# Prefix state of a linear attention from V projections of the prefix, with the first modulation on VectorE, another ternary split and a new order of work

### What is the reference?

```python
mod = (silu(c) @ wmod).reshape(2, 6, 1, 256)         # sa, ca, ga, sb, cb, gb
ga = (2 * (ga >= 0) - 1) * maximum(abs(ga), 0.25)    # gb likewise
h = layernorm(x) * (1 + ca) + sa                     # x: (2, 2048, 256)
q, k, v, g = (h @ W.T + b for each); g = sigmoid(g)  # 16 heads of 16
q, k = elu(rope(q)) + 1, elu(rope(k)) + 1
# over chunks of 64 tokens, S and Z running sums that include the own chunk:
S = S + k.T @ v;  Z = Z + k.sum();  o = g * (q @ S) / (q @ Z + 1e-6)
x = x + ga * (o @ Wo.T + bo)
h = layernorm(x) * (1 + cb) + sb
ternary(w): s = mean(|w|) + 1e-8;  clip(round(w / s), -1, 1) * s
x = x + gb * ((silu(h @ ternary(Wup).T) * (h @ ternary(Wgate).T)) @ ternary(Wdown).T)
```

### What was edited?

- Prefix: V is now projected for every prefix group too, copied by ScalarE with a factor from the valid flags, and K times V is summed in PSUM with small fp32 products. The sum of rows times k, its copy, the V bias row and the last product with the V weights are gone.
- First modulation: VectorE multiplies the transposed weights by a broadcast row of silu(c) and sums, in place of 16 matmuls of one column.
- Ternary split: for all six halves ScalarE takes sign and then magnitude in place (with the sum), and VectorE does one compare times sign.
- The output projection is one fp32 product in place of three float16 ones, with one copy of the attention rows in place of a high and a low part.
- x is laid out so that each group is one contiguous block; the order of the loads and of the calls on all engines is new.

```diff
+HALVES = (("v", 0), ("v", 1), ("v", 2), ("v", PG), ("g", PG), ("v", 3), ("v", 4), ("v", 5), ("v", PG + 1), ("g", PG + 1))
-                sp.dma_start(x_sb[:, tiles(g)], x[:, tiles(g)]).then_inc(x_loaded[g], 16)
+                sp.dma_start(x_sb[:, tiles(g)], x[g].rearrange("p (s d) -> p s d", s=TILES)).then_inc(x_loaded[g], 16)
             def sum_abs(n):
+                act.wait_ge(sign_made, n + 1)
+                nc.scalar.activation(wf_cut[n], wf_cut[n], ACT.Abs, accum_out=abs_sums[:, m, q:q + 1]).then_inc(abs_made, 1)
+            def sign(n):
+                nc.scalar.activation(w3_cut[n], wf_cut[n], ACT.Sign).then_inc(sign_made, 1)
+            def values(g):
...
+                    nc.scalar.activation(v_pre[:, n % 2, :, :, 0:QF], quads(by_tile(VALUE)), ACT.Copy,
+                                         scale=valid_scale[:, TILES * g:TILES * g + 1]).then_inc(half_read, 1)
             def modulation():
+                for j in range(2 * DC):
+                    nc.vector.scalar_tensor_tensor(mod_products[:, j], wmod_t[:, j], 1.0, silu_c[:, DC:DC + D], ALU.mult, ALU.mult,
+                                                   accum_out=mods[:, j:j + 1]).then_inc(mod_sums, 1)
+            def ternary(n):
+                nc.vector.scalar_tensor_tensor(w3_cut[n], wf_cut[n], thr[:, n // 2:n // 2 + 1], w3_cut[n], ALU.is_gt, ALU.mult)\
+                  .then_inc(ternary_made, 1)
             def sum_prefix(g):
-                        last = nc.tensor.matmul(ps_m[:, c], n1[:, TILES * g + s, c * P:(c + 1) * P], k_pre[:, n % 2, s],
+                            last = nc.tensor.matmul(ps_pre[QF * u:QF * (u + 1), h], k_pre[:, n % 2, s, f], v_pre[:, n % 2, s, 2 * h + u],
             def project_output(i, s):
-                    nc.tensor.matmul(ps_y[i][s], o_hi[:, i, c, toks], wo_hi[:, c], start=c == 0, stop=False)
-                    nc.tensor.matmul(ps_y[i][s], o_hi[:, i, c, toks], wo_lo[:, c], start=False, stop=False)
-                    last = nc.tensor.matmul(ps_y[i][s], o_lo[:, i, c, toks], wo_hi[:, c], start=False, stop=c == DC - 1)
+                    last = nc.tensor.matmul(ps_y[i][s], o_t[:, i, c, toks], wo_scaled[:, c], start=c == 0, stop=c == DC - 1)
```

The calls of TensorE from the numerator of the first own group on:

```diff
             numerator(0)
-            sum_kv(1)
-            project_gate(1)
+            project_half("v", 7)
             turn_output(0, 0)
             turn_output(0, 1)
+            sum_kv(1)
             project_output(0, 0)
-            turn_queries(1)
             project_output(0, 1)
+            project_half("g", 7)
+            turn_queries(1)
+            turn_norm(0, 0)
+            turn_norm(0, 1)
             numerator_states(1)
             numerator(1)
+            up_gate(0, 0)
             turn_output(1, 0)
+            up_gate(0, 1)
             turn_output(1, 1)
-            turn_norm(0, 0)
-            turn_norm(0, 1)
             project_output(1, 0)
             project_output(1, 1)
-            up_gate(0, 0)
-            up_gate(0, 1)
+            up_gate(0, 2)
+            up_gate(0, 3)
             turn_norm(1, 0)
             turn_norm(1, 1)
-            up_gate(0, 2)
-            up_gate(0, 3)
+            down(0, 0)
+            down(0, 1)
             up_gate(1, 0)
             up_gate(1, 1)
             up_gate(1, 2)
             up_gate(1, 3)
-            down(0, 0)
-            down(0, 1)
+            down(1, 0)
             down(0, 2)
             down(0, 3)
-            down(1, 0)
             down(1, 1)
```

On VectorE, after the residual of the first own group:

```diff
             residual(0, 1)
-            compare(0)
+            elu_one(9)
+            normalise_second(0, 0)
+            normalise_second(0, 1)
+            ternary(3)
+            modulate(0)
+            modulate_low(0)
             gate_num(1, 0)
             gate_num(1, 1)
             divide(1, 0)
             divide(1, 1)
-            normalise_second(0, 0)
-            clip(3)
-            normalise_second(0, 1)
...
-            modulate(0)
-            modulate_low(0)
```

More of the change, by code:

```diff
@@ L633, in _ @@
             normalise(4)
-            weights_high()
             modulate_first(3)
+            sign(0)
+            sign(1)
             exp(0)
+            values(0)
             modulate_first(4)
+            sum_abs(0)
+            sign(2)
+            values(1)
+            sign(3)
+            exp(1)
+            exp(2)
             normalise(5)
-            value_bias()
+            normalise(6)
+            normalise(7)
             gate_magnitudes()
             modulate_first(5)
-            normalise(6)
-            exp(1)
-            sum_abs(0)
+            values(2)
+            exp(3)
             modulate_first(6)
-            values(0)
-            exp(2)
-            output_high()
+            sign(4)
+            exp(4)
+            sign(5)
+            values(6)
+            modulate_first(7)
             sum_abs(1)
-            exp(3)
             sum_abs(2)
+            gate_tanh(0)
+            exp(5)
             sum_abs(3)
@@ L654, in _ @@
             sum_abs(5)
-            normalise(7)
-            exp(4)
-            modulate_first(7)
-            exp(5)
+            values(3)
+            queries(0)
             exp(6)
-            queries(0)
+            values(4)
             exp(7)
-            gate_tanh(0)
-            prefix_sums()
+            values(5)
             exp(8)
-            values(1)
+            values(7)
+            attention_rows(0, 0)
+            attention_rows(0, 1)
             exp(9)
-            attention_high(0, 0)
-            attention_high(0, 1)
-            ternary(1)
+            queries(1)
             gate_tanh(1)
-            queries(1)
-            load_silu()
-            ternary(2)
-            attention_high(1, 0)
-            attention_high(1, 1)
-            down_gates()
             modulate(0)
-            ternary(3)
             silu(0, 0)
+            attention_rows(1, 0)
             silu(0, 1)
             hidden_high(0, 0)
+            attention_rows(1, 1)
+            hidden_high(0, 1)
+            silu(0, 2)
+            down_gates()
+            silu(0, 3)
             modulate(1)
-            silu(0, 2)
-            silu(0, 3)
+            load_silu()
             silu(1, 0)
-            hidden_high(0, 1)
             hidden_high(0, 2)
-            silu(1, 1)
             hidden_high(0, 3)
             hidden_high(1, 0)
+            silu(1, 1)
             hidden_high(1, 1)
-            ternary(5)
             silu(1, 2)
+            silu(1, 3)
             hidden_high(1, 2)
-            silu(1, 3)
             hidden_high(1, 3)
@@ L978, in _ @@
             tile_stats(2)
+            scale_valid()
             mean_var(1)
+            bias_low()
+            condition()
+            key_weights_low()
+            spread_valid(0)
+            spread_valid(1)
             modulation()
-            spread_shift()
-            key_weights_low()
             tile_stats(3)
-            norm_high(0)
-            spread_condition()
             tile_stats(4)
             mean_var(2)
-            bias_low()
+            norm_high(0)
             norm_high(1)
+            weights_low(0)
             norm_high(2)
+            weights_low(1)
             rotate(0)
+            rotate(1)
+            cut_above(0)
+            norm_high(3)
             tile_stats(5)
+            elu_one(0)
+            rotate(2)
             tile_stats(6)
             mean_var(3)
-            weights_low(0)
-            cut_above(0)
-            weights_low(1)
-            elu_one(0)
-            norm_high(3)
-            norm_high(4)
-            rotate(1)
-            rotate(2)
-            gate_signs()
             cut_above(1)
-            elu_one(1)
-            rotate(3)
             cut_above(2)
+            spread_condition()
             tile_stats(7)
             mean_var(4)
+            norm_high(4)
+            elu_one(1)
             elu_one(2)
+            rotate(3)
+            spread_valid(2)
+            rotate(4)
             cut_above(3)
+            gate_signs()
+            elu_one(3)
+            cut_above(4)
             norm_high(5)
+            output_bias()
+            second_columns()
+            elu_one(4)
             norm_high(6)
-            rotate(4)
-            elu_one(3)
-            value_weights()
             rotate(5)
-            cut_above(4)
-            add_abs()
-            second_columns()
-            scales()
-            elu_one(4)
-            clip(1)
+            rotate(6)
+            spread_valid(3)
             norm_high(7)
-            rotate(6)
             elu_one(5)
             rotate(7)
-            output_bias()
+            spread_valid(4)
+            add_abs()
+            scales()
+            ternary(0)
+            spread_valid(5)
             mask_state(0, 0)
+            ternary(1)
             mask_state(0, 1)
@@ L1033, in _ @@
             elu_one(7)
+            mask_prefix()
             rotate(9)
-            clip(2)
-            mask_prefix()
-            elu_one(8)
             gate_num(0, 0)
```

(43 more changed lines are left out.)

394 lines of the change are left out of this document (152 added, 242 removed).

### Where does the old version spend its time?

One profiled execution on the slowest core, in us unless ns is written; L12 is line 12 of the kernel. 1 busy time (PEld: TensorE's weight loads), 2 busy tenths in 40 slices (PEclk: granted clock), 3 DMA queues, 4 the chain that ended last, 5 costly groups with the idle time before them and its releaser, 6 DMA issues.

```text
span 105.5 us, 2109 instructions; the slowest of 8 cores (101.6 to 105.5 us)
## 1 busy us (share of the span) xinstructions
PE 85.4 (81%) x780; PEld 71.1 (67%) x780; DVE 76.7 (73%) x182; ACT 60.0 (57%) x106; POOL 67.0 (64%) x74
## 2 busy tenths in 40 slices
PE   0019996789999999499999999733599999999970
PEld 0019994487499988287888788622476988878850
DVE  0404859999988999796398568799999997522741
ACT  4030995399959899670453255791274555596200
POOL 7140503999879589609588994989372230999930
PEclk9999999999999999975999999999557999999997
DMA  3899999899981000000000000000000000000022
GB/s 81 198 278 179 193 365 411 256 318 336 364 289 56 3 0 6 0 0 0 0 0 3 6 0 6 0 0 0 0 0 9 0 0 0 0 0 6 0 98 101
DMA packets 5246, 9.40 MB, mean 89 GB/s; under 512 B 370, under 2 KB 2802, under 8 KB 5236
## 3 DMA queue, kind: packets, MB, share of 16 engines
q1 hardware_dynamic: 5236, 9.27, 29.1%
HBM read 8.74 MB, written 0.52 MB: 88 GB/s over the span
## 4 chain that ended last, share of the span: by engine, by line
PE 39%; DVE 31%; DMA 10%; POOL 7%; issue 5%; ACT 3%; SPq 3%; DVEq 0%; ACTq 0%
DMA x_sb<-in_x 10%; PE bank L1218 8%; PE bank L1351 5%; PE bank L1352 5%; DVE stats L705 3%; PE bank L1370 3%; PE bank L1372 3%; DVE neg L743 2%; DVE rot L734 2%; POOL n_lo L367 2%; DVE neg L736 2%; DVE k_pre L756 2%; PE bank L1143 2%; DVE n_hi L719 2%; PE bank L1173 2%
## 5 line engine op out<-in xcount | busy, mean ns | idle before, releaser
L1173 PE MATMUL bank<-wa_hi,n_hi 128*128 128x256 f16 x56 | 15.3, 273 | 0.8 <-POOL n_lo L367 0.5
L1177 PE MATMUL bank<-wa_hi,n_lo 128*128 128x256 f16 x56 | 15.3, 272 | 0.0
L1175 PE MATMUL bank<-wa_lo,n_hi 128*128 128x256 f16 x56 | 15.3, 272 | 0.0
L361 POOL TENSOR_TENSOR rot<-rot,neg 128x512 f32<-128x512 f32 x10 | 13.7, 1383 | 2.0 <-DVE neg L736 2.0
L1351 PE MATMUL bank<-n_hi,w 128*128 128x256 f16 x64 | 14.4, 276 | 0.3 <-issue 0.2
L1352 PE MATMUL bank<-n_lo,w 128*128 128x256 f16 x64 | 14.4, 275 | 0.0
L351 POOL TENSOR_TENSOR rstd<-var_s,minus_half 128x4 f32<-128x4 f32 (+1 forms) x5 | 6.6, 1322 | 11.7 <-DVE var_s L714 11.6
L1218 PE MATMUL bank<-k_pre,n 128*128 128x256 f32 x48 | 12.7, 420 | 0.0
L413 POOL TENSOR_TENSOR hid_lo<-n 128x512 f16<-128x512 f32 x7 | 8.3, 1217 | 6.2 <-ACT n L615 6.2
L584 ACT ACTIVATE n<-x_sb,offset,rstd 128x256 f32<-128x256 f32 x16 | 8.5, 591 | 5.9 <-POOL offset L355 5.9
L367 POOL TENSOR_TENSOR n_lo<-o,n_hi 128x512 f16<-128x512 f32 x7 | 8.2, 1191 | 5.2 <-DVE n_hi L719 5.2
(11 more groups left out here) (144 smaller groups left out, 226.1 us busy)
## 6 DMA issues: line engine op xcount, KB each, us to landing
x_sb<-in_x SPq DMA_DIRECT2D x8, 256.0 KB, 9.0
wmod<-in_w_mod_b SPq DMA_DIRECT2D x1, 1024.0 KB, 9.8
wf<-in_w_up SPq DMA_DIRECT2D x1, 1024.0 KB, 12.8
wf<-in_w_gate SPq DMA_DIRECT2D x1, 1024.0 KB, 15.0
wf<-in_w_down SPq DMA_DIRECT2D x1, 1024.0 KB, 16.5
wa<-in_w_vqg SPq DMA_DIRECT2D x1, 768.0 KB, 11.7
wmod<-in_w_mod_a SPq DMA_DIRECT2D x1, 512.0 KB, 5.8
wa<-in_w_k SPq DMA_DIRECT2D x1, 256.0 KB, 7.8
```

What stands on the lines that cost most here:

```text
L361: nc.gpsimd.tensor_tensor(pairs(rot[:, u % 2]), pairs(rot[:, u % 2]), pairs(neg[:, u % 2])[:, :, ::-1], ALU.add)\
L1173: nc.tensor.matmul(dst[:, s], n1_hi[:, g, c, toks], wa_hi[:, c, cols], start=s == 0 and c == 0, stop=False, skip_group_check=True)
L1175: nc.tensor.matmul(dst[:, s], n1_hi[:, g, c, toks], wa_lo[:, c, cols], start=False, stop=False, skip_group_check=True)
L1177: nc.tensor.matmul(dst[:, s], n1_lo[:, g, c, toks], wa_hi[:, c, cols], start=False, stop=False, skip_group_check=True)
```

### What were the times without the change?

| what | value |
|---|---|
| time, median of 3 runs | 107.76 us (106.89 to 107.88) |
| profiled execution: its own time, span | 107.24 us, 105.5 us |
| busy in the span: PE, DVE, ACT, POOL | 85.4, 76.7, 60.0, 67.0 us |
| ACT busy in 25 to 35 us and 35 to 45 us of the span | 8.53 and 8.61 of 10 us |
| DVE busy in the same two stretches | 9.16 and 8.97 of 10 us |
| POOL subtraction for the ternary split, L403, x4 | 9.5 us busy, 2385 ns each |
| ACT copy of one group's V projection, L561 | 594 ns each |
| ACT sign of one weight half, L520, x4 | 1053 ns each |
| last matmul piece in the chain of waits | at 101.51 us, 0.12 us |
| DMA into x_sb in the chain of waits | 10.07 us, from 4.18 us |

### What happened to the run time?

Change in run time: -4.9%.

The changed kernel takes 101.56 us (median of 4 runs, 101.17 to 102.22) against 107.33 us for the kernel before on the same chip: a ratio of 0.951, 95% interval 0.947 to 0.955. The profiled execution took 102.22 us by its own time, with a span of 100.4 us on its slowest core. In a later comparison, on another chip, the ratio was 0.955 (0.947 to 0.962).

The account below looks back on a forecast made before the run. It took data waits to bound the kernel to about 15 us, then VectorE and TensorE together up to the first numerator. Gains 4.3 - 2 + 1.5, about 3.8 us, gave 104 us, with 100 to 108.3 us in 8 of 10 cases.

Parts of the forecast that it names:

- other work that moves in: Behind the first numerator: about 2 us of the second group's work moves in among the first group's products.
- The term for the order: Behind the first numerator: normalising, one ternary split and modulation follow directly, so up products start at about 75.5 us, 4.3 us sooner.
- The term for the clock: Behind the first numerator: with less idle time before the products, some 1.5 us of low TensorE clock come back.
- The term for the middle: Prefix: TensorE's work hardly shrinks; V projections (9.2 us) and small products (2.3 us) replace 10.4 us of products: a draw.
- The start: First modulation: it waits for a later load, which the cheaper start of the chain about repays.
- The way to the other side: In the middle: ScalarE's added work delays K and Q's exp chain by 5 us, time 109 us; chance of slower 0.15.

### Why the prediction's range held, and which of its terms were wrong

The measured 101.56 us lies in the forecast range of 100 to 108.3 us, 2.4 us below the 104 us named as likeliest. Its sum was 4.3 us for the order of work less 2 us of other work that moves in, and 1.5 us for the clock: 3.8 us. The profiles show 4.25 us less 1.82 us, nothing for the clock where the sum put it, and 2.62 us ahead of the first numerator that the sum didn't have: 5.05 us between the profiled executions, 5.8 us between the medians. That the sum came as near as it did is in part luck, since the 1.5 us stood in for gains that it had put at nothing.

**The main cause.** The first up product of the feed-forward part starts 6.87 us sooner, at 72.94 us in place of 79.81, and TensorE is busy from there to the last down product, which takes 1.82 us longer than before since some of the second group's work now stands in it. Of the 6.87 us, 4.25 lie between the first numerator of the core's own tokens and that product, where the first group's normalisation and modulation now follow its residual directly. The other 2.62 us lie ahead of the numerator, where projecting V for every prefix group fills TensorE's waits. With the old order of calls behind the first numerator put back alone, the first stretch grew by 6.1 us and the ratio to the kernel before went from 0.951 to 0.980. With the old prefix sums alone, and less work than their full form, the first numerator came 4.2 us later and the ratio went to 0.987.

**The term for the order held in size, but the order doesn't earn it alone.** The prediction read a gap of 9.2 us between the variance of the first own group and its first up product, and put the gain at 4.3 us, with 2 us of the second group's work moving in among the up products. The gap is 4.4 us now, 4.8 less, and the stretch from the first numerator to the variance 0.5 us longer (8.1 in place of 7.6); together 4.25 us, and 1.82 behind. It was read from what stood between those two events on VectorE and TensorE, line by line. What the prediction left out is that the other parts of the change are needed for it: in the changed kernel the same stretch of 12.57 us is 16.53 us with the three output products put back and 20.52 us with the old ternary split put back, close to or above the 16.82 us of the kernel before.

**The term for the clock was wrong in its place.** The prediction added 1.5 us for a clock that would no longer fall to 0.73 behind the first numerator. TensorE had half its clock there from 74 to 80 us, and now has 1.00. But with filler products that kept the clock at 1.00 in that stretch of the kernel before, the stretch kept its length (16.84 against 16.82 us) and the whole time changed by a ratio of only 0.997 (0.992 to 1.001): TensorE came to the first up product early and waited 1.6 us for VectorE. VectorE was busy for 9.16 of 10 us from 65 to 75 us in the kernel before, and that number, which the prediction quoted, pointed to the engine that a higher TensorE clock doesn't help. Elsewhere a low clock did lie on the path. Ahead of the first numerator, from 46 to 50 us of the kernel before, eight prefix products took 3.48 us at a clock near one half, some 1.7 us more than at the full clock, and that stretch is gone. And with the old order in the changed kernel the second group's output product, ahead of the first up product, took 3.41 us at half the clock in place of 1.73.

**The term for the middle was wrong.** The prediction called the prefix a draw because TensorE's work stays about the same. The work does: from first projection to first numerator it is 41.8 us before and 42.0 after, counted at the full clock. (The small products are 96 instructions, not 48, at 0.62 us for 16, so 3.7 us in place of the predicted 2.3.) But the time went from 46.84 to 42.38 us, since TensorE's idle time there fell from 3.35 to 0.40 us and the 1.7 us of low clock went: a V projection needs rows and no rope or elu, so it can stand where TensorE used to wait. With the old sums in the new order the idle time was 5.6 us. What was wrong was to take the time of the stretch to be TensorE's work alone.

**The start was mis-sized.** The prediction had the late load of the modulation weights repaid by a cheaper start of the chain. The first projection starts at 17.99 us, 1.84 us later than before. Yet loading those weights first made the kernel 1.7 us slower (103.18 against 101.51 us), since biases and key weights then come late: the biases kept ScalarE waiting for 6.9 us in place of 1.8. So the late start is real, and this edit can't take it back.

**The way to the other side didn't come about.** The prediction feared that ScalarE, filled with signs, magnitudes and V copies, would delay the exp chain of K and Q by 5 us. ScalarE did fill up, to 9.83 of 10 us from 35 to 45 us, but TensorE was busy for all of that stretch, so nothing waited on it that mattered.

**What the prediction did not see is that the parts don't add up.** Undone one at a time in the changed kernel, the order costs about 3 us (0.029 of the old time), the prefix form 4 us (0.036), the output product 6.9 us, and the old ternary split 9.2 us against another kernel on its chip; the whole change is worth 5.8 us. And the new order alone, with the old operations in it, made the kernel before 6.6% slower. The order moves the first group's chain of VectorE, GpSimd and TensorE right behind the residual, and in the places tried that pays only when GpSimd has no subtractions of 2.4 us there: in the kernel before with the new order, such a subtraction held up the state sums from 68.91 to 71.13 us and another the hidden splits from 89.45 to 91.76 us. The new split is what frees GpSimd for it. GpSimd was never the busiest engine: it worked for 67.0 us of the span before and 55.3 after. Of the 6.9 us of the output product, 3.5 us are seen as waits for low parts of rows and about 1.3 us come from the place of one GpSimd subtraction; the rest is not divided, and other places for the old operations were not tried.

### What carries over to other kernels?

Price an order of work by what stands between two events on the path, line by line; that term came out within 0.2 us here, though only together with the work that the other edits took away. Work of an engine is not the time of a stretch: ask what it waits for, and at which clock it runs, on the path. Before a low clock is counted as a loss, ask which engine TensorE waits for at the end of that stretch; one low stretch of this kernel cost nothing and another some 1.7 us. Work on an engine with time to spare (GpSimd here) is not free if it sits in the list between two steps of the path, and a reordering and the removal of such work may each be worthless or harmful alone.

### What did the hardware show that was not expected?

Some VectorE instructions don't slow down a little beside a GpSimd instruction, they last until its end. With the old ternary split in the changed kernel, an fp32 product of two SBUF tiles of 0.46 us, a normalisation of 0.41 us and a cast of about 0.3 us stretched to 2.57, 2.44 and 1.95 us, each ending within 0.3 us of the GpSimd subtraction of 2.35 to 2.53 us beside it. VectorE's residual sums at 72.14 us, which read PSUM, and the statistics at 72.60 us kept their 0.42 and 0.43 us during the subtraction that began at 71.47 us. The Trainium skill, page SBUF — State Buffer, section SBUF: two separate sides, describes the shared port pair as an exclusive lock that is held for the full instruction while the loser fully blocks, for VectorE instructions in a two-port mode or, against a GpSimd instruction that reads SBUF, with two SBUF inputs. The trace agrees in that all three ran on to the end of the subtraction; in which mode an instruction ran no run shows. The statistics read SBUF with one input and were not held.

One chip held TensorE at a granted clock of 0.81 while it was busy without a pause, here in the changed kernel with the early load (30 to 40 us):

```profile
30.00:40.00 10.00, 10.00 (x77) 7.70 (x74) 9.22 (x26) 8.40 (x16) 8.28 (x10) 0.81 0.28 39
```

On another chip the same kernel had 1.00 there and took 103.18 in place of 106.18 us. The kernel before, whose TensorE has pauses, took 106.67 us on the chip with the low clock, no more than elsewhere; the unedited changed kernel was not run there. The Trainium skill, page TensorE: Matmul & The Clock Gate, Part 1, names a third state of 13/16 of the clock, 81.2%, as a peak-current limit of a whole die. The number agrees. Both dies showed it, but not alike: the four cores of one die had 0.81 for all of 30 to 40 us, those of the other only until 35 or 36 us and then 1.00 again, with TensorE just as busy. The lesson for the comparison was to run the unedited kernel beside the edit before believing a difference between chips.
